# Bias columns loaded once in the first attention, and another order of loads and stores in the convolutions' last layers

## What was changed

The bias columns of three layers (`L1_b1`, `L3_b1`, `L3_b2`) go into one tile that is kept throughout, loaded by SyncE in the first attention; the convolutions no longer load them. At a convolution's start all weight pieces of the first job are issued ahead of the bias rows and the scale. In the last layer of `p7`, `xin` and `fin` have three slots instead of two (two still in `p3`). When the last relation of a group begins, the first x tiles are issued, then the remaining weight pieces of the next job, and only then the loop over result tiles, which stores a tile as soon as it is made and then loads the x tile three (in `p3` two) further on.

```diff
+        self.bias_cols = sb("bias_cols", [128, 3, 7], F32)
+        self.bias_cols_in = ctx.enter_context(nc.semaphore("bias_cols_in"))
 ...
# attention, SyncE:
                 if given:
                     read_wide(1)
+                for n, a in enumerate(columns):
+                    sp.dma_start(k.bias_cols[:, n, :a.shape[0] // 128], a.rearrange("(o p) -> p o", p=128),
+                                 allow_slow_non_contiguous=True).then_inc(k.bias_cols_in, 16)
                 if left < heads:
                     sp.wait_ge(cols_made, 2)
 ...
# convolve:
+    XR = 2 if spare is None else 3
-        bias_cols = sb("bias_cols", [128, len(layers), ob], F32)
+        bias_cols = k.bias_cols[:, first_col:]
-        xin = sb("xin", [P, 2, cw], F32) if spare is None else spare[0]
-        fin = sb("fin", [P, 2, cw], F32) if spare is None else spare[1]
+        xin = sb("xin", [P, XR, cw], F32) if spare is None else spare[0]
+        fin = sb("fin", [P, XR, cw], F32) if spare is None else spare[1]
 ...
+                def load_x(s, t):
+                    layer = layers[s.layer]
+                    at, w = layer.groups[s.g]
+                    f = NT * s.g + t
+                    if f >= XR:
+                        sp.wait_ge(fin_made, f - XR + 1)
+                    sp.dma_start(xin[:, f % XR, :w],
+                                 layer.x.rearrange("(t p) f -> p t f", p=P)[:, t, at:at + w]).then_inc(x_in[f % XR], 16)
 ...
+                def begin_rows(s):
+                    if s.c:
+                        return
 ...
+                    if not keeping(s):
+                        for t in range(XR):
+                            load_x(s, t)
+                        return
 ...
                 def rows_io(s):
 ...
                     for t, _, _ in layer.units(s.g, s.c):
                         f = NT * s.g + t
-                        if f >= 2:
-                            sp.wait_ge(fin_made, f - 1)
-                        sp.dma_start(xin[:, f % 2, :w], xs[:, t, at:at + w]).then_inc(x_in[f % 2], 16)
-                        if t >= 1:
-                            sp.wait_ge(fin_made, f)
-                            sp.dma_start(outs[:, t - 1, at:at + w], fin[:, (f - 1) % 2, :w]).then_inc(stored[(f - 1) % 2], 16)
-                    if s.c == len(layer.chunks) - 1:
 ...
+                        sp.wait_ge(fin_made, f + 1)
 ...
+                        sp.dma_start(outs[:, t, at:at + w], fin[:, f % XR, :w]).then_inc(stored[f % XR], 16)
+                        if t + XR < NT:
+                            load_x(s, t + XR)
 ...
-                for l, layer in enumerate(layers):
-                    if not layer.natural:
-                        sp.dma_start(bias_cols[:, l, :layer.width // 128], layer.bias.rearrange("(o p) -> p o", p=128),
-                                     allow_slow_non_contiguous=True).then_inc(bias_in, 16)
+                load_w(0, raw_slots, piece_kb[0][1])
                 sp.dma_start(bias_rows[:], last.bias.partition_broadcast(P)).then_inc(row_bias_in, 16)
                 sp.wait_ge(k.inv_out, 16)
                 load_scale(a_steps[0])
-                load_w(0, raw_slots, piece_kb[0][1])
 ...
                     some = load_range(s)
-                    if layer.natural and s.kind == "A" and s.r == len(layer.rels) - 1:
-                        rows_io(s)
+                    ending = layer.natural and s.kind == "A" and s.r == len(layer.rels) - 1
+                    if ending:
+                        begin_rows(s)
                     if some:
                         load_w(*some)
+                    if ending:
+                        rows_io(s)
```

More of the change, by code:

```diff
@@ L1857, in attention @@
 def attention(nc, k, tag, heads, ch, v, parts, rows=None, given=0, bias=None, diag=None, slots=6, e=None, fill=(), more=None,
-              fill_x=None, ahead_in=None):
+              fill_x=None, ahead_in=None, columns=()):
     cw = min(ch, 256)
@@ L2739, in schedule, with convolve @@
     return steps
-def convolve(nc, k, tag, layers, hi, lo, raw_slots, w_slots, node_type=None, ew_dram=None, top=None, spare=None, keep=None, x_ready=0):
+def convolve(nc, k, tag, layers, hi, lo, raw_slots, w_slots, node_type=None, ew_dram=None, top=None, spare=None, keep=None, x_ready=0, first_col=0):
     cw = max(w for layer in layers for _, w in layer.groups)
@@ L2800, in convolve @@
         scale_in = [sem(f"scale_in{n}") for n in range(2)]
-        bias_in = sem("bias_in")
         row_bias_in = sem("row_bias_in")
-        x_in = [sem(f"x_in{n}") for n in range(2)]
+        x_in = [sem(f"x_in{n}") for n in range(XR)]
         fin_made = sem("fin_made")
-        stored = [sem(f"stored{n}") for n in range(2)]
+        stored = [sem(f"stored{n}") for n in range(XR)]
         kept_in = sem("kept_in")
@@ L2952, in load_emb, with keeping @@
                     sp.dma_start(ewp[0:6, job % 2, :w].bitcast(F32), ew_dram[which, :, at:at + w]).then_inc(ew_in[job % 2], 16)
+                def load_x(s, t):
[6 more added lines that the diff above has]
+                                 layer.x.rearrange("(t p) f -> p t f", p=P)[:, t, at:at + w]).then_inc(x_in[f % XR], 16)
+                def keeping(s):
+                    return keep is not None and s.g == len(layers[s.layer].groups) - 1
+                def begin_rows(s):
+                    layer = layers[s.layer]
+                    if s.c:
+                        return
+                    if spare is not None and s.g == 0:
+                        sp.wait_ge(unit_done, next(q.unit for q in steps if q.layer == s.layer and q.kind != "V") + 1)
+                    if keep is not None and s.g == 0:
+                        sp.wait_ge(k.x_out, x_ready)
+                    if not keeping(s):
+                        for t in range(XR):
+                            load_x(s, t)
+                        return
+                    at, w = layer.groups[s.g]
+                    xs = layer.x.rearrange("(t p) f -> p t f", p=P)
+                    outs = layer.out.rearrange("(t p) f -> p t f", p=P)
+                    sp.wait_ge(v_done, NT * next(q.v + 1 for q in reversed(steps) if q.kind == "V"))
+                    for n, some in enumerate((slice(0, 2), slice(2, 6), slice(6, NT))):
+                        sp.dma_start(keep[:, some, at:], xs[:, some, at:]).then_inc(keep_in[n], 16)
+                    for n in range(XR):
+                        sp.wait_ge(stored[n], 16 * ((NT * s.g - n + XR - 1) // XR))
+                    sp.dma_start(keep[:, :, :at], outs[:, :, :at]).then_inc(kept_in, 16)
                 def rows_io(s):
@@ L2957, in rows_io @@
                     at, w = layer.groups[s.g]
-                    xs = layer.x.rearrange("(t p) f -> p t f", p=P)
                     outs = layer.out.rearrange("(t p) f -> p t f", p=P)
[L2960 to L2975, removed]
@@ L2984, in rows_io @@
-                    if s.c == len(layer.chunks) - 1:
-                        f = NT * (s.g + 1)
-                        sp.wait_ge(fin_made, f)
-                        sp.dma_start(outs[:, NT - 1, at:at + w], fin[:, (f - 1) % 2, :w]).then_inc(stored[(f - 1) % 2], 16)
+                        sp.wait_ge(fin_made, f + 1)
+                        if keeping(s):
+                            sp.dma_start(outs[:, t, at:], keep[:, t, at:]).then_inc(k.x_out, 16)
+                            continue
@@ L3014, in _ @@
                     some = load_range(s)
-                    if layer.natural and s.kind == "A" and s.r == len(layer.rels) - 1:
-                        rows_io(s)
+                    ending = layer.natural and s.kind == "A" and s.r == len(layer.rels) - 1
+                    if ending:
+                        begin_rows(s)
                     if some:
                         load_w(*some)
-                for slot in range(2):
-                    sp.wait_ge(stored[slot], 16 * NT * (len(last.groups) - (keep is not None)) // 2)
+                    if ending:
+                        rows_io(s)
+                for slot in range(XR):
+                    sp.wait_ge(stored[slot], 16 * ((NT * (len(last.groups) - (keep is not None)) - slot + XR - 1) // XR))
                 if keep is not None:
@@ L3104, in _ @@
                     load_counts(a_steps[1])
-                act.wait_ge(bias_in, 16 * sum(not layer.natural for layer in layers))
+                act.wait_ge(k.bias_cols_in, 16 * 3)
                 for s in steps:
@@ L3169, in _ @@
                                       ALU.is_equal).then_inc(one_hot, 1)
-                dve.wait_ge(bias_in, 16 * sum(not layer.natural for layer in layers))
+                dve.wait_ge(k.bias_cols_in, 16 * 3)
                 dve.wait_ge(row_bias_in, 16)
@@ L3211, in _ @@
                                     continue
-                                if f >= 2:
-                                    dve.wait_ge(stored[f % 2], 16 * (f // 2))
-                                dve.wait_ge(x_in[f % 2], 16 * (f // 2 + 1))
```

(15 more changed lines are left out.)

## What the kernel has to compute

```python
x = x + gat_two_layers(relu(layernorm(x)))                      # network 0
h = relu(layernorm(x))                                          # network 1: two graph convolutions
h = relu(A @ (h @ W1) + b1)                                     # A: normalised adjacency with self loops
x = x + (A @ (h @ W2) + b2)
x = x + gat_with_residuals(relu(layernorm(x)))                  # network 2
h = concat([relu(layernorm(x)), node_emb[node_type]])           # network 3: three relational layers
for w_rel, w_root, b in layers:                                 # 896 -> 896 -> 768 -> 768
    h = relu(sum(mean_r(h @ w_rel[r]) for r in range(3)) + h @ w_root + b)
x = x + h
```

## Baseline

| | |
|---|---|
| median of three runs | 3734.01 us |
| profiled execution: its time, its span | 3743.74 us, 3741.9 us |
| TensorE matmul busy | 3231.3 us (86%) |
| weight load busy (overlaps) | 3069.4 us (82%) |
| VectorE, ScalarE, GpSimd busy | 1709.5 us, 1163.9 us, 542.1 us |
| mean granted TensorE clock | 0.919 of full speed |
| chain that ended last: PE, DMA | 37%, 5% |

### Profiler output for the unedited kernel

One profiled execution on the slowest core, in us unless ns is written; L12 is line 12 of the kernel. 1 busy time (PEld: TensorE's weight loads), 2 busy tenths in 40 slices (PEclk: granted clock), 3 DMA queues, 4 the chain that ended last, 5 costly groups with the idle time before them and its releaser, 6 DMA issues. The chain is left out here.

```text
span 3741.9 us, 54085 instructions
## 1 busy us (share of the span) xinstructions
PE 3231.3 (86%) x21337; PEld 3069.4 (82%) x21337; DVE 1709.5 (46%) x3362; ACT 1163.9 (31%) x2086; POOL 542.1 (14%) x695
## 2 busy tenths in 40 slices
PE   7856886788986789993979799999999999999898
PEld 7746875687985778882976489999999999999898
DVE  6767876753323876646767612222231212311212
ACT  3352332324434322233424312223332222312122
POOL 0001000011110631102420021111112111111110
PEclk9958887797997989995989899999999999999999
DMA  2221101131122121102132223232332313122322
GB/s 81 62 40 39 43 7 23 29 97 38 29 68 94 48 50 49 39 25 91 46 99 78 58 59 84 64 91 81 82 88 58 84 50 83 50 59 74 95 57 70
DMA packets 270476, 230.53 MB, mean 62 GB/s; under 512 B 97923, under 2 KB 257609, under 8 KB 270152
## 3 DMA queue, kind: packets, MB, share of 16 engines
q1 hardware_dynamic: 157202, 160.50, 15.4%
q10 hardware_dynamic: 112950, 65.63, 6.3%
HBM read 192.13 MB, written 33.96 MB: 60 GB/s over the span
## 5 line engine op out<-in xcount | busy, mean ns | idle before, releaser
L3277 PE MATMUL psum<-p_w_hi,h_lo 128*125 128x384 f32 (+1 forms) x1680 | 533.6, 318 | 45.3 <-POOL p_w_lo L3040 32.0
L3278 PE MATMUL psum<-p_w_lo,h_hi 128*125 128x384 f32 (+1 forms) x1680 | 531.3, 316 | 0.0
L3280 PE MATMUL psum<-p_w_hi,h_hi 128*125 128x384 f32 (+1 forms) x1680 | 530.8, 316 | 0.0
L3338 PE MATMUL psum<-p_c_st,p_v_lo 125*128 125x312 f32 (+1 forms) x1800 | 511.5, 310 | 15.7 <-ACT p_c_st L3099 15.7
L2401 PE MATMUL psum<-v,g_e 125*125 125x193 f32 (+4 forms) x2320 | 429.2, 345 | 93.3 <-DVE g_e L2201 93.2
L3338 PE MATMUL psum<-p_c_st,p_v_hi 125*128 125x312 f32 (+1 forms) x1800 | 508.9, 308 | 0.0
L2401 PEld LDWEIGHTS psum<-v,g_e 125*125 125x125 f32 x2320 | 387.5, 203 | 126.4 <-DVE g_e L2201 57.2
L3099 ACT CAST p_c_st<-p_c 125x624 fp32r<-125x624 uint16 (+2 forms) x450 | 286.3, 680 | 394.6 <-DMA p_c<-c_dram 215.7
L3181 DVE TENSOR_TENSOR p_v_lo<-psum,p_v_hi 125x384 fp32r<-125x384 f32 (+1 forms) x210 | 109.2, 520 | 549.6 <-ACT p_v_hi L3115 549.5
L3277 PEld LDWEIGHTS psum<-p_w_hi,h_lo 128*125 128x125 f32 x1680 | 316.1, 188 | 50.9 <-POOL p_w_lo L3040 29.7
L3338 PEld LDWEIGHTS psum<-p_c_st,p_v_lo 125*128 125x128 f32 x1800 | 338.6, 191 | 17.8 <-ACT p_c_st L3099 17.8
(11 more groups left out here) (308 smaller groups left out, 5740.0 us busy)
## 6 DMA issues: line engine op xcount, KB each, us to landing
p_c<-c_dram ACTq DMA_DIRECT2D x45, 761.7 KB
p_w_raw<-in_L_gnn_w_rel_dram SPq DMA_DIRECT2D x96, 192.0 KB
p_c<-c_dram ACTq DMA_DIRECT2D x30, 610.4 KB
p_c<-c_dram ACTq DMA_DIRECT2D x15, 766.6 KB
p_w_raw<-in_L_gnn_W_dram SPq DMA_DIRECT2D x84, 128.0 KB
c_dram<-counts SPq DMA_DIRECT2D x15, 610.4 KB
p_scale<-inv_dram SPq DMA_DIRECT2D x54, 156.0 KB, 5.2
p_xin<-x_dram SPq DMA_DIRECT2D x50, 125.0 KB
```

The source lines that it names most:

```text
L3277: pe.matmul(prod, lo[:, b, cols], w_hi[:, slot, :w], start=(b == 0), stop=False)
L3278: pe.matmul(prod, hi[:, b, cols], w_lo[:, slot, :w], start=False, stop=False)
L3280: ins = pe.matmul(prod, hi[:, b, cols], w_hi[:, slot, :w], start=False, stop=end)
L3338: return pe.matmul(ps[:, 2 + u % UB, :n], v[:, b, off:off + size], counts_at[:, :n], start=start, stop=stop, skip_group_check=True)
```

## Forecast, written ahead of the run

The prediction took TensorE as the limit nearly throughout, with gains only where it idles. Starts of 2.4 and 5.6 us, together 8, and zero in the last layer: 3734 less 8 gives 3726 us, range 3717 to 3734.

## Measured

About level: a run takes 0.24% less time than it did.

The changed kernel takes 3724.45 us (median of 10 runs, 3721.21 to 3729.82) against 3734.51 us measured beside it: a ratio of 0.9976 with a 95% interval of 0.9966 to 0.9985, 9 us less (6 to 13).

A forecast was written before the change was run, and what follows sets the result against it.

The forecast's parts named there:

- the starts: Starts of both convolutions: GpSimd's wait for the third weight piece falls to that for the fifth, together 8.0 us won.
- the second's at zero: Second convolution's last layer: half a microsecond won against as much lost to earlier x loads crowding the count load, zero.
- one term too large: Second convolution's start: GpSimd's wait for the third weight piece falls from 9.51 to 3.94 us, 5.6 us won.
- The fear that the bias rows: Slower case, about 3742 us: late bias rows hold up VectorE's first results by 5 us; chance of slower 0.07.
- the wait for x is not the limit: Last layer, first group's last relation: VectorE waits 35.9 us for x, but TensorE waits 11.6 for counts, 0.5 for VectorE.
- the price: Second convolution's last layer: earlier x loads crowd the last relation's count load, put at half a microsecond lost.
- half a microsecond won: Second convolution's last layer: gain from three slots, where TensorE waits only 0.5 us for VectorE.

## Looking back

### Why the time was right and half of the reasons were not

**The cause of the outcome.** The change made the kernel 9 us faster (ratio 0.9976) as the sum of two gains and a loss. The new order of weights, x tiles and stores in the first convolution's last layer wins most: alone it gave a ratio of 0.9952, and in the traces its two groups take 15 us less. The new starts of both convolutions win 6 us in the trace; alone they gave 0.9978. Three slots for x tiles and results in the second convolution's last layer lose: that part alone gave 1.0016, and with it taken out of the change the ratio was 0.9947, 11 us better than the whole. The prediction had the starts at 8 us, the first convolution's last layer not at all and the second's at zero. The two misses, 15 us won and 10 lost, mostly cancel; that 3726 us came so close to the measured 3724.45 is luck, a wrong sum with a right total.

**The starts: right in mechanism, one term too large.** The prediction was that weight pieces issued ahead of the bias and the scale would spare TensorE GpSimd's wait. It took GpSimd's wait for the third weight piece, which stood behind bias and scale, down to its wait for the fifth, which did not: 3.30 to 0.93 us in the first convolution, 9.51 to 3.94 in the second. In the first it came out exactly, 0.93 us, and the stage is 2.3 us shorter (2.4 forecast). In the second the wait fell to 4.39, but that for the fifth piece rose from 3.94 to 4.38, and the stage is 4.1 us shorter where 5.6 were forecast. A likely reason, not tested, is that two count loads run beside the weights there, and with everything moved 5 us forward the fifth piece too lands while they run. Taking the lesser of two waits as the value for both assumed that the second one stays. TensorE's wait for GpSimd in the second convolution's start fell by 4.7 us. The wait itself has partly moved: bias rows and scale now stand ahead of the seventh piece, and GpSimd's wait for that one rose from 0.97 to 3.14 us in the first convolution and from 1.00 to 4.03 in the second. It belongs to the next job, and TensorE does not wait for it in these stretches.

The bias columns are scattered words of 4 bytes. The Trainium skill, "DMA: Bandwidth & Descriptors", section "Rules for kernel authors", says that a load with a last dimension that isn't contiguous becomes one descriptor per element, and advises against it. The trace agrees: by its packet records, the changed kernel moves 2480 packets of 4 bytes more than the kernel before between 340 and 410 us, for the 2432 words of the three loads. They take 7.6 to 13.5 us to land, median 11.4, and hold SyncE's queue for 12.0 us, but TensorE's next matmuls in the attention begin at 380.28 us, where they began at 380.29.

The fear that the bias rows, now behind the weights, would hold up VectorE's first results didn't come true: VectorE's first wait ended with them in both starts, but TensorE's matmuls wait in either stretch only for the weights that GpSimd splits, 8.1 us where it had been 10.3 and 17.0 us where it had been 21.7.

**The first convolution's last layer: the missing term.** The prediction looked for idle TensorE at the starts and in the layer where slots were added; the last layer of the other call of the same function, whose slots stay at two, is not in its sum. But the order in the queue changed for both. Before, the loop's first store came first, then four weight pieces that wait one by one for a raw slot, then the third x tile; VectorE waited 6.13 us for that tile and never caught up, since each later tile is issued only after an earlier one is used. So the group's tenth and last tile was late, with it the next product's first results, and TensorE stood idle for 6.9 us. When it went on, the granted clock was still down (0.74 of full speed in the mean of that stretch, between its two levels of 2.4 and 1.2 GHz), which cost another 1.5 us by estimate; the changed kernel shows neither, and its clock there is 1.00. The reading that would have found it is the one made for the second convolution: ask, for each stretch where the changed lines run, which wait of TensorE names VectorE.

**The second convolution's last layer: right that the wait for x is not the limit, wrong that the loss is zero.** VectorE's 35.9 us of waiting for x tiles fell to 0.6 and bought nothing, as forecast: TensorE's own wait there was for the counts. The prediction also named the price, x loads that crowd the count loads, but looked for it in the third relation and set it against half a microsecond won. It read the second relation's count load of 14.84 us as one without x traffic. It isn't: the first x tiles of a group are issued in that very stretch, two before, three now, since the queue runs ahead of the engines. The queue in the kernel before, at the time of that count load (3378.57 us):

```profile
3371.21 7.47 SPq L2925 DMA_DIRECT2D p_w_raw<-in_L_gnn_w_rel_dram  x4
3378.72 0.72 SPq L2980 DMA_DIRECT2D spare<-x_dram  x2
```

And in the changed kernel, where it is issued at 3351.06 us:

```profile
3345.25 5.65 SPq L2930 DMA_DIRECT2D p_w_raw<-in_L_gnn_w_rel_dram  x3
3350.94 1.13 SPq L2966 DMA_DIRECT2D spare<-x_dram  x3
3355.11 62.38 SPq L2930 DMA_DIRECT2D p_w_raw<-in_L_gnn_w_rel_dram  x4
```

ScalarE's there, before and after. Before:

```profile
3388.25 1.80 ACTq L3082 DMA_DIRECT2D p_c<-c_dram  x1
3393.43 2.65 ACT L3099 CAST p_c_st<-p_c 125x500 fp32r<-125x500 uint16 x5 [5.37 <-DMA p_c<-c_dram]
```

After:

```profile
3360.37 4.88 ACTq L3102 DMA_DIRECT2D p_c<-c_dram  x1
3368.63 2.65 ACT L3119 CAST p_c_st<-p_c 125x500 fp32r<-125x500 uint16 x5 [8.45 <-DMA p_c<-c_dram]
```

The count load on its way takes 2.7 us longer to land (17.55 us where it took 14.84), the issue of the next one takes ScalarE 3.1 us longer, and TensorE waits longer for the cast counts. Its wait in that stage, and the 80 matmuls behind it in the chain that ended last, before (first two lines) and in the changed kernel:

```profile
PE psum L3336 <- ACT p_c_st L3099: 0.8, 1, 0.8
3394.09 14.36 PE psum L3336 x80
...
PE psum L3356 <- ACT p_c_st L3119: 3.6, 1, 3.6
3369.29 15.66 PE psum L3356 x80
```

So the 3.9 us that the stage loses are 2.8 us of waiting and 1.3 us of slower matmuls, to within 0.2 us: behind the longer wait the granted clock was 0.50 from 3368.8 to 3372.2 us, the lower of its two levels, where the kernel before had 1.00 throughout. With the third slot taken away the loss went (ratio 0.9999 against 1.0016, each with only this layer changed); with three slots kept, but x begun only when the second relation was through, the stage fell below that of before, 66.7 us in both groups, and the whole change's ratio from 0.9976 to 0.9943. Together they show that one tile more costs when it loads at a moment when counts are on the critical path.

Why one tile of 187.5 KB weighs so much beside count loads of 610.4 KB is argued, not shown. In a stretch of the first convolution in the kernel before, where only x and result tiles of 125 partitions moved (13 us from 1044 us on), the DMA share was 0.33 with 97 GB/s, though VectorE waited for these tiles. At that rate one tile more is 2 us of transfer, an estimate. The Trainium skill, "DMA: Bandwidth & Descriptors", section "Why a DMA increments its semaphore by 16 and not by 1", says that a transfer is spread over the largest number of engines up to 16 that divides the outer dimension of both its sides, beginning with the lowest-numbered. For 125 that would be 5 of 16, an estimate of 0.31 from that page, so that counts, x and results would all queue on the same five engines. The measured share lies close to it. The packet records fit too: in that stretch five or six packets were under way at once for 82% of the time, and from 1034 to 1040 us, when weight pieces of 128 partitions moved as well, up to 20. But the records name no engine, and how one more tile there makes 2.7 us isn't shown.

In the third relations, where x tiles now come sooner beside the counts, the whole change lost 2.0 and 1.3 us; with only this layer changed it was 0.1 and 1.9. That is a loss of 2 to 3 us in sum, whose place and cause aren't settled.

### What to carry to other kernels

When an edit changes a function that is called twice, read the waits of both calls: here the one whose sizes stayed the same held 15 of the microseconds. An order in a queue is a dependency like any other; a load that stands behind others which wait for slots waits with them, and the engine that is then late passes it on to the next stage. And a prefetch is not free because it is early: ask what is on the critical path at the moment when it will run, and begin it behind that; one wait moved the same three slots from a loss of 10 us to none.

### What was not expected of the hardware

The issue of a count load took ScalarE 0.74 to 0.77 us in most chunks of the last layer, but 1.80, 4.88 and up to 9.23 us in some, and ScalarE's casts stood behind it. The issue of 4.88 us lay in the second relation with three x tiles beside the counts; with the x tiles begun later the same issue took 0.74 us. A crowded transfer thus seems to delay not only its own data but the engine that asks for the next.

```profile
3462.28 9.23 ACTq L3082 DMA_DIRECT2D p_c<-c_dram  x1
```

That row is the timeline of the kernel before, in the third relation of the first group.
